# Where ternary weights are made, when pair rows are fetched, and how many stages a ternary layer's pipeline has

**Profiler page.** How to read it: one execution, slowest core, us unless ns; L and a number is a source line. 1 busy time by engine, 2 the same in 40 slices (tenths; PEclk the granted TensorE clock), 3 DMA queues, 4 the chain that set the end, 5 groups by cost and what they waited for, 6 DMA issues and landing times. The chain is left out here.

```text
span 2523.3 us, 42640 instructions
## 1 busy us (share of the span) xinstructions
PE 2034.0 (81%) x13467; PEld 1242.7 (49%) x13467; DVE 1814.2 (72%) x4020; ACT 1403.7 (56%) x3553; POOL 1186.2 (47%) x1393
## 2 busy tenths in 40 slices
PE   5999698996799999999999849837835437887487
PEld 2444265663567776777777646514412223333144
DVE  4899485665799999999998663368837756888254
ACT  0777422451688888888888713215634423677343
POOL 3444102443788888888887523276312204333100
PEclk9999779998999999999999959958866656899699
DMA  4466313782300000000000042379610025576100
GB/s 133 138 188 171 100 48 106 249 260 82 59 16 20 20 22 16 20 20 22 16 16 3 1 151 88 117 188 237 174 47 1 0 87 133 153 198 159 44 1 34
DMA packets 256886, 223.20 MB, mean 88 GB/s; under 512 B 36441, under 2 KB 237756, under 8 KB 256028
## 3 DMA queue, kind: packets, MB, share of 16 engines
q1 hardware_dynamic: 231932, 173.06, 24.3%
q0 software_dynamic: 12240, 32.39, 5.1%
q10 hardware_dynamic: 12496, 15.03, 1.8%
HBM read 141.98 MB, written 79.32 MB: 88 GB/s over the span
## 5 line engine op out<-in xcount | busy, mean ns | idle before, releaser
L844 ACT ACTIVATE a_PT<-bank 128x512 f32<-128x512 f32 x640 | 355.8, 602 | 148.7 <-PE bank L607 132.3
L734 DVE TENSOR_REDUCE a_nm<-bank 128x2 f32<-128x512 f32 x640 | 409.2, 683 | 35.1 <-PE bank L600 32.9
L600 PE MATMUL bank<-a_stack_k,a_stack_q 48*128 48x256 bf16 (+2 forms) x1280 | 263.2, 298 | 108.9 <-DVE a_nm L734 75.3
L2913 PE MATMUL bank<-f_w,f_zc 128*128 128x512 bf16 x1152 | 283.9, 383 | 22.8 <-DVE f_zc L3021 18.2
L3233 POOL TENSOR_TENSOR f_hr<-f_hr,half_pow 128x4 f32<-128x4 f32 x192 | 244.5, 1273 | 84.8 <-DVE f_hr L3030 84.6
L607 PE MATMUL bank<-a_stack_q,a_stack_k 51*128 51x256 bf16 (+2 forms) x1280 | 252.2, 287 | 8.6 <-ACT a_PT L844 8.0
L600 PEld LDWEIGHTS bank<-a_stack_k,a_stack_q 48*128 48x128 bf16 (+2 forms) x1280 | 91.7, 99 | 272.9 <-DVE a_nm L734 195.8
L3125 ACT ACTIVATE f_Pm<-bank,f_nmax 128x128 f32<-128x128 f32 x512 | 182.5, 382 | 73.5 <-DVE f_nmax L3045 73.5
L622 PE MATMUL bank<-a_PT,a_V 128*32 128x256 f32 x2560 | 188.3, 416 | 1.4 <-ACT a_PT L844 1.4
L2913 PEld LDWEIGHTS bank<-f_w,f_zc 128*128 128x128 bf16 x1152 | 112.2, 99 | 123.0 <-issue 25.4
L3222 POOL TENSOR_TENSOR f_cf<-f_cbr,f_cmr 128x516 f32<-128x516 bf16 x128 | 157.0, 1226 | 12.6 <-DVE f_cb L3070 11.0
(11 more groups left out here) (370 smaller groups left out, 4721.2 us busy)
## 6 DMA issues: line engine op xcount, KB each, us to landing
cut<-a_parts SPq DMA_DIRECT2D x96, 192.0 KB
cut<-a_parts SPq DMA_DIRECT2D x144, 128.0 KB
o<-a_O SPq DMA_DIRECT2D x32, 512.0 KB
a_stack_q<-cut SPq DMA_DIRECT2D x64, 192.0 KB
a_stack_k<-cut SPq DMA_DIRECT2D x64, 192.0 KB
m_w<-in_w SPq DMA_DIRECT2D x32, 368.0 KB
moe_out<-m_oe ACTq DMA_DIRECT2D x32, 256.0 KB
a_num<-o SPq DMA_DIRECT2D x48, 128.0 KB
```

The source lines that it names most:

```text
L600: x = t.matmul(ps[:, n * D:(n + 1) * D], self.stack_q[rows, i, slot, n * P:(n + 1) * P], self.stack_k[rows, i, slot, :], start=True, stop= ...
L734: v.tensor_reduce(self.nm[:, g % 2, :, at % self.J, at // self.J], self.k.bank[h % 3][:, :].rearrange("p (n m) -> p n m", n=2), AX.X, ALU. ...
L844: a.activation(self.PT[:, h % 8, :, :].rearrange("p m n -> p (m n)"), self.k.bank[3 + h % 3][:, :], ACT.Exp).then_inc(self.a_exp.sem, 1)
L2913: x = t.matmul(ps[:, :], self.zc[:, b % 2, j, c_, :], self.fp8.w3[:, m, c_, at:at + BANK], start=(m == 0 and c_ == 0), stop=(m == 2 and c_ ...
```

**Old kernel.**

- time, median of 3: 2521.53 us (2519.36 to 2526.52)
- the profiled execution's own time: 2525.09 us
- its span in the profile: 2523.3 us
- mean granted TensorE clock: 0.888
- TensorE (matmul) busy: 2034.0 us, 81%
- VectorE busy: 1814.2 us, 72%
- ScalarE busy: 1403.7 us, 56%
- GpSimd busy: 1186.2 us, 47%

**Computes.**

```
# layer 1 ffn: 8 experts, each token goes to 2 of them
logits = xn @ Wr;  top_w, top_i = top_k(softmax(logits), 2)
y = sum over the 2 experts: w * ((silu(xn @ Wg) * clip(xn @ Wu)) @ Wd)

# layers 2 and 3 ffn: weights rounded to -1, 0, 1
m = mean(|W|);  Wt = clip(round(W / m), -1, 1)
# layer 2 only: activations rounded to 8 bits, before and after the hidden layer
s = max(|x|, eps) / 127;  xq = clip(round(x / s), -128, 127)
h = silu((xq @ Wgate_t) * s * m) * ((xq @ Wup_t) * s * m)
h = rmsnorm(h) * ln_weight;  hq, s2 = the same rounding of h
x = x + (hq @ Wdown_t) * s2 * m
```

**Change tried.** Three things. The loads, sums and rounding of both ternary layers' weights move from the attentions of layers 2 and 3 into the loop over the 39 expert tiles: sums at two pieces a tile from tile 4 on, totals at tile 13, rounding at two instructions a tile after that. In the attention of layer 2 the pair rows are fetched three batches ahead, and at another place in GpSimd's order. The ternary ffn of layer 2 becomes seven stages in place of five; the rounding to integers of a batch, the transposes behind it and its square now fall into a later or earlier step than before.

```diff
@@ MoeTop2.sp
+        weights = chain.from_iterable(x.loads(sp) for x in self.ternaries)
         for j in range(self.NT):
             r = j % self.RO
+            for _ in range(3 if j else 6):
+                next(weights, None)
@@ MoeTop2.dve
+        sums = chain.from_iterable(x.sums(v) for x in self.ternaries)
+        rounding = chain.from_iterable(x.rounding(v) for x in self.ternaries)
         for i in range(self.NT + 3):
             if 0 <= i - 1 < self.NT:
                 self.product(v, i - 1)
+            if 4 <= i < self.TOTAL:
+                next(sums, None)
+            if i > self.TOTAL:
+                next(rounding, None)
             if i >= 3:
                 self.copy_out(v, i - 3)
             if i == 1:
                 self.places(v)
+            if 4 <= i < self.TOTAL:
+                next(sums, None)
+            if i == self.TOTAL:
+                v.wait_ge(self.p_xT.sem, self.p_xT.at(i + 1))
+                for n, x in enumerate(self.ternaries):
+                    x.means(v, self.at_total(n))
+            if i > self.TOTAL:
+                next(rounding, None)
@@ Attention.dve
-            if 0 <= t < 60:
-                next(sums, None)
...
-            if t > 61:
-                next(steps, None)
@@ Attention.act
-        if self.ternary:
-            self.ternary.load(a)
@@ Attention.pool
-                if self.pairs and at + 2 < B:
-                    self.pairs.gather(g, at + 2)
+                if self.pairs and at == 0:
+                    self.pairs.gather(g, 2)
...
+            at = self.starts(t, 15)
+            if at is not None and self.pairs and at + 3 < B:
+                self.pairs.gather(g, at + 3)
@@ Bitnet.steps
-        for n in range(B + 4):
-            yield [n - d if 0 <= n - d < B else None for d in range(5)]
+        for n in range(B + 6):
+            yield [n - d if 0 <= n - d < B else None for d in range(7)]
```

More of the change, by code:

```diff
@@ L1 @@
 from contextlib import ExitStack
+from itertools import chain
 import numpy as np
@@ L102, in __init__ @@
         self.sig = Signals(nc, ctx)
-        self.bank = [ctx.enter_context(nc.psum_tensor(f"bank{i}", [P, BANK], F32)) for i in range(8)]
+        self.psum = ctx.enter_context(nc.psum_tensor("bank", [P, 8 * BANK], F32))
+        self.bank = [self.psum[:, i * BANK:(i + 1) * BANK] for i in range(8)]
         self.X = self.sb("X", [P, B, D])
@@ L125, in sb, with two_banks @@
         return (ctx or self.ctx).enter_context(self.nc.sbuf_tensor(name, shape, dt))
+    def two_banks(self, n):
+        return self.psum[:, 2 * n * BANK:2 * (n + 1) * BANK]
     def barrier(self, engine, n):
@@ L234, in allocate, with allocate_work, loads @@
         s = lambda name, shape, dt=F32: self.k.sb(f"{self.names[0]}_{name}", shape, dt, ctx)
+        self.w16, self.m = s("w16", [P, 3, self.width], BF16), s("m", [P, 3])
+    def allocate_work(self, ctx):
+        s = lambda name, shape, dt=F32: self.k.sb(f"{self.names[0]}_{name}", shape, dt, ctx)
         self.w = s("wf", [P, 3, self.width])
-        self.w16 = s("w16", [P, 3, self.width], BF16)
-        self.sums_, self.sum, self.m, self.inv = s("sums", [P, 3, len(self.pieces)]), s("sum", [P, 3]), s("m", [P, 3]), s("inv", [P, 3])
+        self.sums_, self.sum, self.inv = s("sums", [P, 3, len(self.pieces)]), s("sum", [P, 3]), s("inv", [P, 3])
     def signals(self):
         claim = self.k.sig.claim
[L241 to L245, removed]
+        self.d_w = [claim(f"t_d_w{j}", len(self.pieces), 16) for j in range(3)]
+        self.v_sum, self.p_total, self.v_mean, self.v_w16 = (claim(f"t_{n}", 1) for n in ("v_sum", "p_total", "v_mean", "v_w16"))
+    def loads(self, e):
         for j, n in enumerate(self.names):
-            e.dma_start(self.w[:, j, :], self.k.A[n]).then_inc(self.d_w.sem, 16)
+            for at, size in self.pieces:
+                e.dma_start(self.w[:, j, at:at + size], self.k.A[n][:, at:at + size]).then_inc(self.d_w[j].sem, 16)
+                yield
     def sums(self, v):
         c = self.k.dve
-        v.wait_ge(self.d_w.sem, self.d_w.at(3))
         for j in range(3):
+            v.wait_ge(self.d_w[j].sem, self.d_w[j].at(len(self.pieces)))
             for n, (at, size) in enumerate(self.pieces):
@@ L261, in total @@
         t.wait_ge(self.v_sum.sem, self.v_sum.at(1))
-        return t.matmul(ps[:, 0:3], self.k.ones[:, :], self.sum[:, :], start=True, stop=True)
+        t.matmul(ps, self.k.ones[:, :], self.sum[:, :], start=True, stop=True).then_inc(self.p_total.sem, 1)
     def means(self, v, ps):
-        return v.tensor_scalar(self.m[:, :], ps[:, 0:3], 1.0 / self.count, self.least, ALU.mult, ALU.max)
+        v.wait_ge(self.p_total.sem, self.p_total.at(1))
+        v.tensor_scalar(self.m[:, :], ps, 1.0 / self.count, self.least, ALU.mult, ALU.max).then_inc(self.v_mean.sem, 1)
     def rounding(self, v):
         c = self.k.dve
+        v.wait_ge(self.v_mean.sem, self.v_mean.at(1))
         c.mark(v.reciprocal(self.inv[:, :], self.m[:, :]))
-        yield
         for j in range(3):
@@ L298, with __init__ @@
     LEAD, TURNED, EXP, VALUES, SUM = 40, 21, 22, 24, 53
-    def __init__(self, k, layer, ternary, pairs=None):
-        self.k, self.layer, self.ternary, self.pairs = k, layer, ternary, pairs
+    def __init__(self, k, layer, pairs=None):
+        self.k, self.layer, self.pairs = k, layer, pairs
         self.hd = hd = 16 if layer == 2 else 8
@@ L352, in side @@
             yield "W", self.ended(t, self.SUM + 2)
-        if self.ternary and t == 60:
-            yield "T", 0
     def order(self):
@@ L362, in order @@
                 self.sequence.append(use)
-                if use[0] in "CXQWT":
+                if use[0] in "CXQW":
                     self.by_dve[use] = len(self.by_dve)
@@ L426, in signals @@
         self.g_X = claim("a_g_X", B * (layer != 0))
-        if self.ternary:
-            self.ternary.signals()
     def loads(self, b):
@@ L641, in side_matmuls @@
         ps = self.side_bank(t, (what, at))
-        if what == "T":
-            self.ternary.total(t, ps).then_inc(self.p_m.sem, 1)
         if what == "N":
@@ L674, in dve @@
         self.dve_parameters(v)
-        sums = self.ternary.sums(v) if self.ternary else iter(())
-        steps = self.ternary.rounding(v) if self.ternary else iter(())
         for t in self.steps():
@@ L680, in dve @@
             self.side_vectors(v, t)
-            if 0 <= t < 60:
-                next(sums, None)
[L683 to L688, removed]
-            if t > 61:
-                next(steps, None)
-        for _ in steps:
-            pass
     def dve_parameters(self, v):
@@ L1766, with __init__ @@
     RX, RT, RO = 6, 3, Pairs.RO
-    def __init__(self, k, pairs):
-        self.k, self.pairs, self.rows_out = k, pairs, pairs.rows_out
+    TOTAL = 13
+    def __init__(self, k, pairs, ternaries):
+        self.k, self.pairs, self.rows_out, self.ternaries = k, pairs, pairs.rows_out, ternaries
         self.ctx = ExitStack()
@@ L1797, in allocate @@
         self.oe = self.pairs.oe
+        for x in self.ternaries:
+            x.allocate_work(self.ctx)
+            x.signals()
         self.signals()
@@ L1857, in pe @@
         for i in range(self.NT + 3):
+            if i == self.TOTAL + 2:
+                for x in self.ternaries:
+                    t.wait_ge(x.v_mean.sem, x.v_mean.at(1))
+            if i == self.TOTAL:
+                t.wait_ge(self.a_xT.sem, self.a_xT.at(i - 1))
+                for n, x in enumerate(self.ternaries):
+                    x.total(t, self.at_total(n))
             if i < self.NT:
@@ L1866, in pe, with at_total @@
                 self.down(t, i - 3, own[i - 3])
+    def at_total(self, n):
+        return self.k.bank[self.TOTAL % 2][:, D + 3 * n:D + 3 * n + 3]
     def transposes(self, t, g):
@@ L1989, in dve @@
                 self.places(v)
+            if 4 <= i < self.TOTAL:
+                next(sums, None)
+            if i == self.TOTAL:
+                v.wait_ge(self.p_xT.sem, self.p_xT.at(i + 1))
+                for n, x in enumerate(self.ternaries):
+                    x.means(v, self.at_total(n))
+            if i > self.TOTAL:
+                next(rounding, None)
+        for _ in rounding:
+            pass
     def moments(self, v, g):
@@ L2278, in pe, with hidden_T, input_T @@
         t.wait_ge(self.ternary.v_w16.sem, self.ternary.v_w16.at(1))
-        for b_in, b_hid, _, b_q, b_dn in self.steps():
+        for _, b_xr, _, _, _, b_hr, b_dn in self.steps():
             if b_dn is not None:
                 self.down(t, b_dn)
[L2282 to L2300, removed]
+            if b_xr is not None:
+                self.input_T(t, b_xr)
+                self.hidden(t, b_xr, 0)
+                self.hidden(t, b_xr, 1)
+            if b_hr is not None:
+                self.hidden_T(t, b_hr)
+    def hidden_T(self, t, b):
+        t.wait_ge(self.v_hq.sem, self.v_hq.at(b + 1))
+        if b:
```

(110 more changed lines are left out.)

**Effect.** Run time went down by 2.9%.

The changed kernel took 2449.29 us (median of 4 runs, 2444.47 to 2452.52) and the kernel before 2522.53 us; the ratio is 0.9707, 95% interval 0.9685 to 0.973. That is 73 us less.

The account below looks back on a forecast made before the run. Layer 2's ffn was taken to be bound by VectorE's order, not its work. Terms 33 + 12 + 14 + 5 - 4 = 60 us took 2521.5 to about 2461 us, range 2438 to 2488.

Parts of the forecast that it names:

- a sum of 60 us: Whole kernel: 33 for layer 2's ffn, 12 and 14 for the attentions, 5 for their starts, less 4 in the tiles.
- 33 us: Layer 2's ffn: 37 us less over full steps, about 6 given back, the norm's weight wait moved off the head.
- the filling: Start of layer 2's ffn: no gain of its own; the two added short steps at the ends give back about 6 us.
- the term of the full steps: Layer 2's ffn: a step of 8.6 to 9.2 us instead of 11.65, over some 14 full steps, 37 us less.
- the emptying: End of layer 2's ffn: the two added steps, short ones at the ends, give back about 6 us.
- the head: Start of layer 2's ffn: the wait for the norm's weight moves away, counted within the stage's 33 us; 2 us.
- 26 us off the two attentions: Weights' sums and rounding leave the attentions: about 12 us less in layer 3, 14 in layer 2.
- 5 off their crowded starts: Starts of both attentions: weights' loads leave, and pair gathers no longer stand ahead of the first split; 5 us less.
- 4 back in the tiles: Expert tiles: gaps take about 39 us of moved work, but nearly full VectorE and weights' transfers cost 4 us.

**Why the prediction was right or wrong.**

The forecast was 2461 us (2438 to 2488) by a sum of 60 us; 2449.29 us were measured, 73 less. The direction and the main mechanism were right, not all of the terms.

- **The main cause, the ffn of layer 2: mechanism right, size too small.** It was said that VectorE, busy 71% of that stage, spends the rest waiting for what other engines make within the same step, and that seven stages take most of these waits away, for 33 us. With the new ffn alone in the old kernel the whole time fell from 2524.66 to 2469.79 us, and the stage from 220.19 to 167.02, 53 us. With the whole change the stage fell by 51.6 us, and VectorE's idle time in it from 83.0 to 33.5 us, 49.4 of them; its work stayed, 137.24 us before and 135.04 after. Its listed waits in the eleven steps from the fifth input to the sixteenth went from 35.7 us to none. With one of the two added stages, that of the hidden layer's rounding, taken out again, a wait of 0.83 us came into every step and the step grew from 8.16 to 9.10 us. How the rest of the gain divides between the other added stage and the new order of instructions is not shown. Nor is the part of TensorE's clock: its mean granted clock in the eleven steps was 0.65 before and 0.79 after, a mixture of its levels 1.2 and 2.4 GHz, and of the waits before 8.6 and 8.1 us ended with TensorE's products.
- **The step of the sum that failed was the filling, and the term of the full steps came out by luck.** A step of 8.6 to 9.2 us was forecast, and 14 full steps, for 37 us. From the fifth to the sixteenth input the powers of the input (GpSimd's, one for each batch) lie 1897.71 to 2024.16 us before, 126.45 us, and 1871.05 to 1958.80 after, 87.75 us: 38.7 us less, but in 11 steps, which went from 11.50 to 7.98 us on average (8.17 in the nine of them that are full). The step came out below what was forecast and the count was too high, and the two errors nearly cancel. For the emptying 6 us were given back, and 8.0 were: from the sixteenth power to layer 3's first, 51.48 us before and 59.50 after. At the head, for which the sum took 2 us, 3.8 went (8.20 to 4.41 from the last add to the first power): VectorE waited 7.30 us for the norm's weight there before, and 3.52 us, for the barrier, after. But the first four steps, for which the sum had no term of their own, fell from 34.1 to 16.9 us: 17.2 us. GpSimd's timeline, one row for each of the first five inputs, before:

```profile
1863.65 0.55 POOL L2457 TENSOR_TENSOR b_mv<-b_mv,half_pow 128x1 f32<-128x1 f32 x1 [7.48 <-DVE b_mv L2354]
1870.61 0.55 POOL L2457 TENSOR_TENSOR b_mv<-b_mv,half_pow 128x1 f32<-128x1 f32 x1 [6.41 <-DVE b_mv L2354]
1877.98 1.52 POOL L2457 TENSOR_TENSOR b_mv<-b_mv,half_pow 128x1 f32<-128x1 f32 x1 [1.08 <-DVE b_mv L2354]
1886.39 1.82 POOL L2457 TENSOR_TENSOR b_mv<-b_mv,half_pow 128x1 f32<-128x1 f32 x1 [1.14 <-DVE b_mv L2354]
1897.71 1.82 POOL L2457 TENSOR_TENSOR b_mv<-b_mv,half_pow 128x1 f32<-128x1 f32 x1 [1.55 <-DVE b_mv L2354]
```

and after:

```profile
1854.17 0.55 POOL L2488 TENSOR_TENSOR b_mv<-b_mv,half_pow 128x1 f32<-128x1 f32 x1 [3.69 <-DVE b_mv L2368]
1856.94 0.55 POOL L2488 TENSOR_TENSOR b_mv<-b_mv,half_pow 128x1 f32<-128x1 f32 x1 [2.22 <-DVE b_mv L2368]
1859.72 0.55 POOL L2488 TENSOR_TENSOR b_mv<-b_mv,half_pow 128x1 f32<-128x1 f32 x1 [2.22 <-DVE b_mv L2368]
1864.66 0.55 POOL L2488 TENSOR_TENSOR b_mv<-b_mv,half_pow 128x1 f32<-128x1 f32 x1 [4.39 <-DVE b_mv L2368]
1871.05 0.55 POOL L2488 TENSOR_TENSOR b_mv<-b_mv,half_pow 128x1 f32<-128x1 f32 x1 [3.86 <-DVE b_mv L2368]
```

  Before, the first three steps took 7.0 to 8.4 us, because VectorE's order put the next input behind a wait for the batch ahead of it: at 1869.72 us it began the first batch's product after 2.42 us of waiting for ScalarE, and only behind that, at 1870.39, ended the second input's variance, for which GpSimd had waited 6.41 us. After, the first two steps take 2.8 us. Half of the 17.2 us is waiting: VectorE's idle time in these four steps fell from 12.5 to 3.9 us. The other half is work that the deeper pipeline does later: VectorE's busy time fell by 8.6 us there (21.57 to 13.02) and rose by 10.3 in the emptying (25.44 to 35.75). Taken together the two ends gave 9.2 us, where the sum had given 6 back.
- **The weights' move: right, and a little better.** 26 us off the two attentions, 5 off their crowded starts and 4 back in the tiles were forecast. The move alone took the kernel to 2494.68 us, 30 less: 18.9 in layer 2's attention, 11.3 in layer 3. Of the 11.3, 8.7 are the two batches of layer 3's attention in which weights were rounded: 18.97 and 19.05 us each before, 14.77 and 14.53 with the move alone. The 39 tiles hardly stretched (129.15 us with all of the change, 127.99 before): in 116 us of them TensorE was busy 112 and VectorE only 38.5, which left the work its room. What the loads' move brought apart from VectorE's work is not shown.
- **The pair fetches: wrong in sign.** That they "no longer stand ahead of the first split" was counted as a gain, within the 5 us. By themselves in the old kernel they made layer 2's attention 4 us longer (227.89 for 223.80, one profile each). With the weights moved it took 214.33 and 210.61 us in two profiles with the new place of the fetches and 203.97 to 205.56 in three with the old one, so the place cost 5 to 10 us; with the fetches put back the changed kernel took 2443.01 us. What was overlooked is what the split waits for, by which GpSimd divides a batch's values into parts. It needs a chain: GpSimd's power, VectorE's normalising, ScalarE's copy. The fetches between power and split filled GpSimd's wait for it; moved behind the split, they left GpSimd idle for 1.06 us a batch in the filling and then stood ahead of the next power. The Trainium skill, "PSUM — Partial Sum Buffer", section "Engine vs sequencer instructions", says that the queues of ScalarE, VectorE and GpSimd are strict FIFO. The trace agrees: in the changed kernel the power at 1653.94 us starts only when the second fetch has ended, at 1653.92.

That the forecast lies only 12 us off is luck in part, as two errors lie against each other: the ffn gave 20 us more than its term, the fetches took 5 to 10 where a part of 5 was booked as gain. With the fetches at their old place 2440.45 and 2443.01 us were measured, still in the range but close to its end.

One point stays open. With the weights' move alone, 18.9 of the about 24 us of VectorE's work that left layer 2's attention came back as time. The likely reason is that the transfers bind next: over the middle of that attention the DMA engines' busy share was 0.86 before, with VectorE at 102.55 of 115 us, and 1.00 with the move alone, with VectorE at 85.40 of 100. The windows of the move alone:

```profile
1680.00:1780.00 100.00, 80.45 (x686) 42.67 (x686) 85.40 (x160) 59.68 (x122) 70.54 (x119) 0.85 1.00 249
```

No run took transfers away, so this is argued and not shown.

**What to carry to other kernels.**

In a software pipeline on in-order engines, read the step as busy time plus brackets: a bracket shows a result used too soon after it is asked for, and a stage more for that result, or a later place in the order, can take it away, down to the busy time of the fullest engine (here from 11.65 to 8.16 us, with VectorE busy 97%). Price filling and emptying by their own rows, together, and not by full steps: a deeper pipeline moves work from the first to the second. Work moved to an engine's gaps cost almost nothing here (1.2 us for 39), where that engine wasn't the limit, but an instruction that fills a wait on its own queue is free too where it already stands: before moving it, look at what its engine would then wait for.

**What was not expected of the hardware.**

GpSimd's power of 128x1 elements took 0.55 us in some places and 1.82 in others. A timeline of the ffn before, both engines:

```profile
1955.12 1.27 DVE L2358 SCALAR_TENSOR_TENSOR b_h<-b_h,b_sc,b_lnw 128x1024 f32<-128x1024 f32 x1
...
1955.28 1.82 POOL L2457 TENSOR_TENSOR b_mv<-b_mv,half_pow 128x1 f32<-128x1 f32 x1 [1.55 <-DVE b_mv L2354]
1956.37 0.69 DVE L2395 TENSOR_SCALAR b_h<-b_h 128x1024 f32<-128x1024 f32 x1
```

It began 0.16 us after VectorE's norm, which reads two large inputs from SBUF, and ended at 1957.10, 0.71 us after the norm and just after VectorE's next instruction had ended at 1957.06. Most of it comes with the norm: the one such power behind whose norm VectorE stood idle (at 1877.98 us) still took 1.52 us, and ended 0.41 us after the norm. In the new order, where it runs beside small instructions, it took 0.55 us in all 16 batches. The Trainium skill, "SBUF — State Buffer", section "SBUF: two separate sides", says that VectorE and GpSimd share a pair of ports which one of them holds for a whole instruction while the other is blocked, VectorE's instructions with two SBUF inputs among them, against a GpSimd instruction that reads SBUF; the stretched power, 1.82 us for 0.55, agrees. The issue of a tile's gather may be of the same kind, which no run shows: in the tiles in which VectorE rounds weights it took 1.16 us on average in the changed kernel (20 gathers from 1549 us on) and 1.00 in the same tiles before. The power cost little here: in the whole ffn VectorE waited 1.8 us for it before, and 0.7 after.
